# Graph attention and a recurrence in 128 lanes: 30 steps in place of 32, base rows in two transfers, the check of the ends after the output

## The diff under test

WARM goes from 32 to 30, so there are 30 approximate tiles, 34 main ones and 30 last steps. BACK goes from 4 to 6 slots. The base rows come back in two transfers of 17 rows, issued before the loop of the other loads; before there were four rows ahead of that loop and one in each of its turns. The totals, the additions and the stores move ahead of the check into the block of the sweeps; the check follows the eight additions on VectorE, and each engine waits for the flag. SyncE loads the flag after it has issued the stores, waits for the stores, and then branches. If the sweeps run, totals, additions and stores are done again.

```diff
-WARM = 32
+WARM = 30
...
-        BACK = 4
+        BACK = 6
...
-                def bases(r):
-                    sp.dma_start(wh[:, bass.ds(r * PER, PER), 0:D], base_dram[:, bass.ds(r * PER, PER), :]).then_inc(bases_back, 16)
+                def bases(lo, hi):
+                    sp.dma_start(wh[:, lo:hi, 0:D], base_dram[:, lo:hi, :]).then_inc(bases_back, 16)
...
                     sp.wait_ge(last_out, r - (BACK - 2))
                     sp.dma_start(x1_slot[s], x1_dram[:, bass.ds(r + OFF, 1), :].rearrange("k o d -> k (o d)")).then_inc(x1_back[s], 16)
-                    bases(r)
-
                 sp.wait_ge(freed, QC * L)
                 sp.wait_ge(base_stored, 16 * OFF)
-                for s in range(BACK):
-                    bases(s)
+                bases(0, OFF // 2)
+                bases(OFF // 2, OFF)
                 with sp.Fori(0, WARM // BACK - 1) as i:
                     for s in range(BACK):
                         load_back(BACK * i + BACK + s, s)
...
-        def sweeps(eng, start, step):
-
-            needed = eng.value_load(flag[0:1, 0:1], min_val=0, max_val=1)
+        def sweeps(eng, needed, start, step, again):
+
             with eng.If(needed):
                 with eng.Fori(0, SWEEPS) as q:
                     start(q)
                     with eng.Fori(0, L) as l:
                         step(q * L + l, l)
+                again()
+
+        def asked(eng):
+
+            eng.wait_ge(flag_ready, 1)
+            return eng.value_load(flag[0:1, 0:1], min_val=0, max_val=1)
...
# SyncE, in the block of the sweeps
+                store_out(sp, out_ready, out_stored)
+                needed = asked(sp)
+                sp.wait_ge(out_stored, 16 * OB)
                 sp.sem_inc(g_step, 1)
-                sweeps(sp, lambda q: None, step)
+                sweeps(sp, needed, lambda q: None, step, again)
# TensorE
+                totals(tot_mm)
+                pe.wait_ge(differ, 2)
+                nc.tensor.matmul(ps_t[0][0:1, 0:P], DMX[:, 0:1], ident[:, :], start=True, stop=True).then_inc(differ_max, 1)
+                sweeps(pe, asked(pe), start, step, again)
# ScalarE
+                sweeps(act, asked(act), start, step, lambda: None)
# VectorE
+                add_offsets(dve, tot_mm, off_ready, out_ready)
+                check()
+                sweeps(dve, asked(dve), start, step, lambda: add_offsets(dve, tot_mm2, off_ready2, out_ready2))
```

More of the change, by code:

```diff
@@ L480, in adj_ffn_kernel, with loads @@
         hT_slot = [xnT, hT]
-        PER = OFF // WARM
-        assert PER * WARM == OFF and WARM % BACK == 0
+        assert WARM % BACK == 0 and BACK % 2 == 0
         def steps(eng, body):
-            body(0, 0, True, False)
+            body(0, 0, True, False, 0, 0)
             with eng.Fori(0, WARM // BACK - 1) as i:
                 for s in range(BACK):
-                    body(BACK * i + 1 + s, (1 + s) % BACK, False, False)
+                    body(BACK * i + 1 + s, (1 + s) % BACK, False, False, i, 1 + s)
             for s in range(1, BACK):
-                body(WARM - BACK + s, s, False, s == BACK - 1)
-        def loads(r, s):
-            return 16 // BACK * r + (16 - 16 // BACK * s)
+                body(WARM - BACK + s, s, False, s == BACK - 1, 0, WARM - BACK + s)
+        def loads(i, k):
+            return 16 * i + 16 * (k // BACK + 1)
         with nc.Block() as block:
@@ L562, in _ @@
                         load_back(BACK * i + BACK + s, s)
-                sp.wait_ge(bases_back, 16 * WARM)
+                sp.wait_ge(bases_back, 32)
                 sp.wait_ge(x1_stored, 16 * L)
@@ L789, in _, with last_step @@
                 act.wait_ge(in_stored, 16 * L)
-                def last_step(r, s, first, final):
+                def last_step(r, s, first, final, i, k0):
                     u = s % 2
@@ L800, in last_step @@
                     if not final:
-                        act.wait_ge(xp_back[ahead], loads(r + 1, ahead))
+                        act.wait_ge(xp_back[ahead], loads(i, k0 + 1))
                         seed(0)
@@ L1045, in last_pick_of, with output @@
                                            op0=ALU.mult, op1=ALU.add).then_inc(last_pick, 1)
-                def output(r, s):
+                def output(r, s, i, k0):
                     u = s % 2
                     base_of = wh[:, bass.ds(r + OFF, 1), 0:D].rearrange("k o d -> k (o d)")
-                    dve.wait_ge(x1_back[s], loads(r, s))
+                    dve.wait_ge(x1_back[s], loads(i, k0))
                     v.tensor_tensor(base_of, x1_slot[s], h_slot[u], ALU.add).then_inc(last_part, 1)
@@ L1084, in last_step @@
                     if not first:
-                        output(r - 1, (s - 1) % BACK)
+                        output(r - 1, (s - 1) % BACK, i, k0 - 1)
                 dve.sem_inc(last_out, 1)
                 steps(dve, last_step)
-                output(WARM - 1, BACK - 1)
+                output(WARM - 1, BACK - 1, 0, WARM - 1)
             @block.tensor
@@ L1183, in _, with x_part @@
                 logits(L - 1, L - 1 - WARM)
-                def x_part(r, s):
+                def x_part(r, s, i, k0):
                     u = s % 2
-                    pe.wait_ge(xp_back[s], loads(r, s))
+                    pe.wait_ge(xp_back[s], loads(i, k0))
                     for bank, (lo, hi) in zip(banks[u], parts):
@@ L1216, in last_step @@
                         last_logits(r - 1, 1 - u)
-                x_part(0, 0)
+                x_part(0, 0, 0, 0)
                 steps(pe, last_step)
@@ L1221, in _ @@
                 last_logits(WARM - 1, 1)
[L1224 to L1246, removed]
+        differ, differ_max, flag_ready = sem("differ"), sem("differ_max"), sem("flag_ready")
         g_load = sem("g_load")
@@ L1264, in sweeps, with totals, store_out, add_offsets @@
                         step(q * L + l, l)
+                again()
+        def asked(eng):
+            eng.wait_ge(flag_ready, 1)
+            return eng.value_load(flag[0:1, 0:1], min_val=0, max_val=1)
+        tot_mm, off_ready = sem("tot_mm"), sem("off_ready")
+        out_ready, out_stored = sem("out_ready"), sem("out_stored")
+        tot_mm2, off_ready2 = sem("tot_mm2"), sem("off_ready2")
+        out_ready2, out_stored2 = sem("out_ready2"), sem("out_stored2")
+        OB = 8
+        OW = L // OB
+        def totals(mm):
+            nc.tensor.matmul(ps_x[:, 0:D], strict, S2[:, 0, :], start=True, stop=True)
+            nc.tensor.matmul(ps_h[:, 0:D], ones, S2[:, 0, :], start=True, stop=True).then_inc(mm, 1)
+        def store_out(sp, ready, stored):
+            for i in range(OB):
+                sp.wait_ge(ready, i + 1)
+                sp.dma_start(out_kl[:, i * OW:(i + 1) * OW, :], wh[:, i * OW:(i + 1) * OW, 0:D]).then_inc(stored, 16)
+        def add_offsets(dve, mm, off, ready):
+            v = nc.vector
+            dve.wait_ge(mm, 1)
+            v.tensor_copy(w1[:, :], ps_x[:, 0:D]).then_inc(off, 1)
+            dve.wait_ge(off, 1)
+            v.tensor_tensor(w2[:, :], ps_h[:, 0:D], w1[:, :], ALU.subtract).then_inc(off, 1)
+            v.tensor_tensor(w1[:, :], w1[:, :], fb[:, 0, :], ALU.mult).then_inc(off, 1)
+            dve.wait_ge(off, 2)
+            v.tensor_tensor(w2[:, :], w2[:, :], fb[:, 1, :], ALU.mult).then_inc(off, 1)
+            dve.wait_ge(off, 4)
+            v.tensor_tensor(w1[:, :], w1[:, :], w2[:, :], ALU.add).then_inc(off, 1)
+            dve.wait_ge(off, 5)
+            for i in range(OB):
+                part = wh[:, i * OW:(i + 1) * OW, 0:D]
+                v.tensor_tensor(part, part, w1[:, :].rearrange("p (o d) -> p o d", o=1).to_broadcast([P, OW, D]),
+                                ALU.add).then_inc(ready, 1)
         with nc.Block() as block:
@@ L1279, in step, with again @@
                     sp.sem_inc(g_step, 1)
+                def again():
+                    sp.wait_ge(g_base, SWEEPS * L)
+                    store_out(sp, out_ready2, out_stored2)
+                    sp.wait_ge(out_stored2, 16 * OB)
+                store_out(sp, out_ready, out_stored)
+                needed = asked(sp)
+                sp.wait_ge(out_stored, 16 * OB)
                 sp.sem_inc(g_step, 1)
-                sweeps(sp, lambda q: None, step)
+                sweeps(sp, needed, lambda q: None, step, again)
             @block.tensor
@@ L1307, in step, with again @@
                     last.then_inc(g_logit, 1)
-                sweeps(pe, start, step)
+                def again():
+                    pe.wait_ge(g_base, SWEEPS * L)
+                    totals(tot_mm2)
+                totals(tot_mm)
+                pe.wait_ge(differ, 2)
+                nc.tensor.matmul(ps_t[0][0:1, 0:P], DMX[:, 0:1], ident[:, :], start=True, stop=True).then_inc(differ_max, 1)
+                sweeps(pe, asked(pe), start, step, again)
             @block.scalar
@@ L1322, in step @@
```

(14 more changed lines are left out.)

## The program it belongs to

```python
def reference(x, adj, W, a, W_ih, W_hh, b_ih, b_hh, W_lin, b_lin, fw_att, bw_att):   # x: 8192 x 256, adj: 8192 x 8192
    h = layernorm(x)
    Wh = h @ W
    e = leaky_relu(Wh @ a[:256] + (Wh @ a[256:]).T, 0.2)
    x = x + elu(softmax(where(adj > 0, e, -9e15), axis=1) @ Wh)
    xp = layernorm(x) @ W_ih.T + b_ih + b_hh
    # one LSTM over all 8192 rows in order
    for t in range(8192):
        i, f, g, o = split(xp[t] + h_t @ W_hh.T)
        c = sigmoid(f) * c + sigmoid(i) * tanh(g)
        h_t = sigmoid(o) * tanh(c)
    pick = argmax(lstm @ W_lin.T + b_lin)          # 0 or 1 for each row
    w = pick * lstm
    inc = cumsum(w)
    return x + 2 * lstm + (inc - w) * fw_att + (inc[-1] - inc) * bw_att
```

## Where the time went without the edit

| | |
|---|---|
| median of three runs | 2674.84 us |
| the profiled execution's own time, and its span | 2675.81 us, 2674.2 us |
| PE busy | 2535.8 us (95%) |
| DVE busy | 2388.3 us (89%) |
| ACT busy | 2135.5 us (80%) |
| POOL busy | 314.4 us (12%) |
| mean DMA rate over the span | 139 GB/s |
| output stores | 8 of 1024 KB, 7.8 us to landing in the median |
| base rows brought back | 32 of 128 KB, 2.2 us to landing in the median |

### Profiler output for the unedited kernel

The page is one execution under the profiler, slowest core; times in us unless marked ns, Lnnn a source line. Parts: engine busy times, 40 slices in busy tenths (PEclk is TensorE's granted clock), DMA queues, the critical chain, the costliest instruction groups (busy, mean ns, idle before and its releaser), DMA issues. The chain is left out here.

```text
span 2674.2 us, 39818 instructions
## 1 busy us (share of the span) xinstructions
PE 2535.8 (95%) x10718; PEld 1955.3 (73%) x10718; DVE 2388.3 (89%) x3616; ACT 2135.5 (80%) x3264; POOL 314.4 (12%) x474
## 2 busy tenths in 40 slices
PE   7699999999999999999999999999999999997883
PEld 6477777777777777877777777777777777774552
DVE  7799999999999999999999999999999999983887
ACT  4688888888888888888888888888888888872662
POOL 5300000000000000000111111111111111121000
PEclk9899999999999999999999999999999999998996
DMA  9455555555655555566555556555556555541444
GB/s 227 106 135 132 135 135 135 148 141 149 149 137 135 134 134 139 142 148 149 143 131 131 135 145 153 142 131 130 140 145 153 139 131 129 145 120 51 141 142 153
DMA packets 106915, 370.58 MB, mean 139 GB/s; under 512 B 24448, under 2 KB 57728, under 8 KB 73984
## 3 DMA queue, kind: packets, MB, share of 16 engines
q1 hardware_dynamic: 92640, 323.50, 50.7%
q0 software_dynamic: 13824, 46.15, 4.5%
q10 hardware_dynamic: 416, 0.52, 0.1%
HBM read 315.49 MB, written 54.59 MB: 138 GB/s over the span
## 5 line engine op out<-in xcount | busy, mean ns | idle before, releaser
L1097 PE MATMUL ps_o<-wh,turnd 128*128 128x257 f32 x8192 | 1848.3, 381 | 11.6 <-DVE turnd L868 11.6
L1097 PEld LDWEIGHTS ps_o<-wh,turnd 128*128 128x128 f32 x8192 | 1538.2, 190 | 281.5 <-issue 47.5
L696 ACT ACTIVATE ex<-raw,small 128x512 f32<-128x512 f32 x1024 | 677.3, 709 | 167.6 <-DVE small L854 167.6
L700 ACT ACTIVATE raw<-raw,small 128x512 f32<-128x512 f32 x1024 | 676.2, 708 | 0.0
L831 DVE CUSTOM_DVE_ANT_0 raw<-t_sb,raw 128x2048 f32<-128x2048 f32 x256 | 583.5, 2280 | 94.5 <-ACT raw L686 87.8
L861 DVE TENSOR_TENSOR raw<-ex,raw 128x1024 f32<-128x1024 f32 x512 | 612.4, 1211 | 30.6 <-ACT raw L700 27.5
L686 ACT ACTIVATE raw<-raw,small 128x2048 f32<-128x2048 f32 x256 | 504.4, 1995 | 167.6 <-DMA raw<-adj 164.2
L868 DVE STREAM_TRANSPOSE turnd<-raw 128x2048 f32<-128x2048 f32 x256 | 590.1, 2305 | 2.7
L1118 PE MATMUL ps_g<-wih,xnT 128*128 128x512 f32 x512 | 231.8, 596 | 0.8 <-ACT xnT L711 0.8
L1127 PE MATMUL ps_g<-whh,hT 128*128 128x512 f32 x512 | 230.2, 592 | 1.2 <-ACT xp L718 1.2
L1118 PEld LDWEIGHTS ps_g<-wih,xnT 128*128 128x128 f32 x512 | 97.7, 191 | 97.7 <-issue 92.6
(11 more groups left out here) (187 smaller groups left out, 1677.9 us busy)
## 6 DMA issues: line engine op xcount, KB each, us to landing
raw<-adj SPq DMA_DIRECT2D x1024, 256.0 KB, 8.9
xp_dram<-xp POOLq DMA_DIRECT2D x64, 512.0 KB, 2.9
raw<-xp_dram SPq DMA_DIRECT2D x32, 512.0 KB, 3.5
wh<-x SPq DMA_DIRECT2D x32, 256.0 KB, 11.9
x_in<-x SPq DMA_DIRECT2D x64, 128.0 KB, 7.0
x_dram<-x POOLq DMA_DIRECT2D x64, 128.0 KB, 2.5
out<-wh SPq DMA_DIRECT2D x8, 1024.0 KB, 7.8
base_dram<-base POOLq DMA_DIRECT2D x32, 128.0 KB, 4.6
```

What stands on the lines that cost most here:

```text
L696: nc.scalar.activation(ex[:, h, g % 2, :], raw[:, u, g, c * W:(c + 1) * W], ACT.Exp, bias=BOUND1[u][:, g:g + 1], scale=1.0)
L700: last = nc.scalar.activation(piece, piece, ACT.Exp, bias=BOUND2[u][:, g:g + 1], scale=SLOPE)
L1097: last = nc.tensor.matmul(ps_o[u][:, 0:D + 1], turnd[:, c % 2, b * P:(b + 1) * P], wh[:, c * BQ + b, 0:D + 1], start=c == 0 and b == 0, st ...
```

## On the chip

Change in run time: -0.47%.

The changed kernel takes 2662.91 us (median of five runs, 2661.07 to 2665.5) against 2674.84 us before: 11.9 us less, a ratio of 0.9953 with a 95% interval of 0.9942 to 0.9963, which is 9.9 to 15.5 us.

The account below looks back on a forecast made before the run. Nothing was taken as throughput-bound where the change acts; the last steps are a serial chain of handovers. Terms: -11.0 + 2.2 - 4.6 + 1 = -12.4 us, giving 2662.4 us, between 2657 and 2668 us.

Parts of the forecast that it names:

- A last step is a handover chain of 5.51 us and two of them go: At the end of the kernel, last steps follow one another at 5.51 us each; two fewer take off 11.0 us.
- Two tiles turn from approximate to main and cost 1.1 us each: In the 64 tiles, a main one takes 36.6 us, an approximate one 35.5; two more main tiles give back about 2.2 us.
- The check is on the path, and products and stores start where it stood: After the last step, products of the totals, additions and stores start where the check started, 4.6 us earlier.
- The check behind the additions costs nothing: On VectorE after the eight additions, the check runs while the last store is still landing and should cost nothing.
- What stays on the path is SyncE's branch after its wait, an estimated 1 us: At the end, SyncE's branch over the sweeps, after its wait for the stores, adds an estimated 1 us.
- The base rows in two transfers take no time from the steps: In the last steps, row loads queued behind the transfers arrive in time; six slots cover 33 us, so nothing is charged.
- The strongest way to a slower time: the ends lie too far apart after 30 steps, the sweeps run, 47,500 us: Ends further apart than 2^-19 make the sweeps run, adding 44,800 us; any slower result was given 0.04.

## Review

### Why the prediction was right, and where one of its terms was not what it was taken for

The main cause of the 11.9 us is the last steps: they run one after the other, 5.50 us each, with no attention tile beside them, and two fewer take 11.0 us off the end. The rest nearly cancels: two dearer tiles +2.2 us, the check off the path -4.6 us, a later end of the last store +1.5 us. The sum is -11.9 us, and 2674.84 to 2662.91 us was measured. The prediction had said 2662.4 us. That both come so close is in part luck: executions of one kernel are up to 4.4 us apart, and one of the predicted terms had the wrong cause.

- *A last step is a handover chain of 5.51 us and two of them go.* It held. The period between gate tanhs was 5.51 us before and 5.50 after, and 5.50 with only 18 steps.
- *Two tiles turn from approximate to main and cost 1.1 us each.* It held for twelve tiles; for two, the traces before and after couldn't show it, as 62 intervals between the tiles' gate tanhs came to 2231.0 and 2230.8 us. Going from 30 down to 18 steps took off another 53.0 us, which is 12 x (5.50 - 1.08); with tiles of one price it would have been 66. The weight loads of the logits' product, which only the main tiles have, are as large as the 1.1 us. In the kernel after, between 1500 and 2200 us, they are busy for 9.9 us and TensorE's loads stand idle for 11.6 us before them, over 19 tiles (76 loads, four a tile): 1.13 us a tile. That they are the cause is not shown; no run left them out. The row (busy, mean ns | idle before, releaser):

```profile
L1139 PEld LDWEIGHTS ps_h<-wl,hT 128*128 128x128 f32 x76 | 9.9, 190 | 11.6 <-ACT hT L727 11.6
```

- *The check is on the path, and products and stores start where it stood.* It held: the products began 4.57 us sooner after the last output. With only the order put back, the kernel took 2666.2 us, 3.3 us more than the changed one.
- *The check behind the additions costs nothing.* It held for the comparison and the flag: with both kept and only the branch over the sweeps left out, in one run, the stretch from the first addition to the end was 28.7 us, as it had been before the change (28.8).
- *What stays on the path is SyncE's branch after its wait, an estimated 1 us.* This step failed in its mechanism. SyncE's branch takes 0.05 us (45 ns at 2659.0 us). What stays is 1.5 us, and goes with the other engines' branch over the sweeps. They take it at 2651.1 us, when three of the eight stores have yet to land; 24 KB of code then come in two packets, from 2655.8 to 2656.8 us, beside the last store. Two of the 16 rings finish late, and the last store is complete only when the later of these is: it sends its last packet at 2658.5 us and SyncE goes on at 2659.0, while the other 14 rings were done by 2657.1. That the two late rings are those that carried the code is concluded from their number and time, as the records name no ring. With the branch and the code that it jumps over left out, the packets and the 1.5 us were both gone.

The rows show the branch ahead of the packets. By the Trainium skill ("Runtime: NRT & Kernel Launch", section "Instruction fetch mechanics") code comes in blocks of 16 KB over a queue that the sequencer drives, and a taken branch to a target outside the fetched window forces a transfer. The trace agrees in one packet, of 16,384 bytes; the other has 8,192, and after the same branch in the kernel before none came.

- *The base rows in two transfers take no time from the steps.* It held, with little to spare. The loads of rows behind them were held up (7.1 us in the issue, up to 14.2 us to landing), and the six slots for rows covered it. The first of these loads was issued at 2459.6 us and landed at 2473.8; ScalarE's copy of that row, the sixth copy of the steps, started at 2481.5 us. With four slots the fourth copy would have needed it, which started at 2470.5 us, so the step would have waited some 3 us. That is an estimate from the trace; no run shows it.
- *The strongest way to a slower time: the ends lie too far apart after 30 steps, the sweeps run, 47,500 us.* They lie within the tolerance for this input, and the sweeps didn't run.

What stays open: which engine's sequencer asked for each of the two packets, and why the same branch in the kernel before, which is taken at 2640.7 us ahead of the stores, is followed by no such packet. With only the order put back, a packet of 16 KB and one of 8 KB came 1.0 to 1.2 us behind the branch, ahead of the stores, and the stores' rings ended together; beside the stores they came 4.6 to 4.7 us behind it. TensorE's own branch took 0.36 us in all four kernels where the packets came and 0.22 us in the kernel before, which makes it the likeliest to have asked for one of them; that is not shown. Open too is why the two rings end 0.6 and 1.4 us behind the last of the other 14, when the packets themselves took 0.31 and 0.88 us.

### What to carry to other kernels

Price a serial stage by the period between two of its steps, and take from it what the step's removal adds elsewhere: here 5.5 us went at the end and 1.1 us came back in the tiles. A difference that is smaller than the scatter between executions is made visible by multiplying it (twelve steps in place of two). Moving a check and its branch beside the last stores hid the check here, but code for the branch then came while the last store was in flight, and the end was set by the slowest ring, 1.4 us behind the other 14.

### What was not expected of the hardware

- A fetch of 24 KB of code, 0.3% of the 8.39 MB stored, went with an end 1.5 us later: two rings out of 16, by their number and time those that carried the code, finished last. They were still sending single packets 0.04 us apart when the other 14 had stopped.
- A load of the flag into a register took 0.49 to 0.55 us with the rings idle, and 1.18 to 1.27 us in the changed kernel, beside the stores.
- A SyncE issue of one 512 KB transfer, 0.33 us by itself, took 7.1 us behind two transfers of 2.2 MB.
